# Three layer-norm normalizations moved from VectorE to ScalarE, and another order of the parts on every engine

## What was changed

The normalizations `c_norm`, `t_xn` and `l_norm` leave VectorE. ScalarE computes them as x·rs + nm, with the scale `rs` and the bias `nm = -mean·rs`. VectorE makes the negated mean in one 128x4 instruction each, GpSimd multiplies it by `rs` in another, and the epsilon is added from a constant tile. The 0.5 in the output gate's Tanh is put into the weights at the start, so that `rsh` is gone. On all engines the parts are in another order; in SyncE's list `c_gw1`, the second half of the broadcast into `W`, now stands ahead of `c_dr`. The preparation's semaphore counts grow with it (not shown), as do the declarations.

```diff
         ORDER = {
             "pe": order(
-                "x_exp0 x_exp1 t_y0 x_exp2 x_exp3 c_us0 x_sec0 x_exp4 x_exp5 t_y1 x_exp6 x_sec1 x_sec2 x_exp7 x_exp8 "
-                "c_us1 x_exp9 x_exp10 c_int0 c_head0 c_head1 c_head2 c_head3 c_head4 c_head5 x_sec3 c_head6 c_head7 "
-                "c_us2 x_exp11 x_exp12 c_int1 c_head8 c_head9 c_head10 c_head11 c_head12 c_head13 c_head14 c_head15 "
-                "c_us3 c_int2 c_head16 c_head17 c_head18 c_head19 c_head20 c_head21 x_sec4 c_head22 x_sec5 c_head23 "
-                "x_exp13 t_xnT c_int3 c_head24 c_head25 c_head26 c_head27 c_head28 c_head29 c_head30 c_head31 h_eT "
-                "x_exp14 f_enc0 h_proj0 f_enc1 h_proj1 f_enc2 f_enc3 x_exp15 h_proj2 f_s2c h_proj3 x_sec6 f_route "
-                "x_sec7 f_logit h_q x_c2s0 x_c2s1 x_c2s2 x_c2s3 f_gT h_gates x_dec0 h_carry h_k c_hoT h_back x_dec1 "
+                "x_exp0 x_exp1 t_y0 x_exp2 x_exp3 c_us0 x_sec0 x_sec1 x_exp4 x_exp5 t_y1 x_exp6 x_exp7 x_sec2 x_exp8 "
+                "x_exp9 c_us1 c_int0 c_head0 x_sec3 x_exp10 x_exp11 c_us2 x_sec4 c_head1 c_head2 c_head3 c_head4 "
+                "c_head5 c_head6 c_head7 x_sec5 c_int1 c_head8 c_head9 c_head10 c_head11 c_head12 c_head13 c_head14 "
+                "c_head15 c_us3 c_int2 c_head16 c_head17 c_head18 c_head19 c_head20 c_head21 c_head22 c_head23 h_eT "
+                "x_exp12 x_exp13 c_int3 c_head24 c_head25 c_head26 c_head27 c_head28 c_head29 c_head30 c_head31 t_xnT "
+                "h_proj0 x_exp14 h_proj1 f_enc0 f_enc1 f_enc2 h_proj2 f_enc3 h_proj3 x_exp15 f_s2c x_sec6 x_sec7 "
+                "f_route h_q f_logit x_c2s0 x_c2s1 h_gates x_c2s2 x_c2s3 h_k f_gT x_dec0 h_carry c_hoT h_back x_dec1 "
                 "h_ex h_sg"),
             "dve": order(
-                "x_exp0 x_exp1 l_st c_u0 c_u1 x_exp2 x_exp3 x_exp4 l_norm x_exp5 x_exp6 c_p0 x_exp7 x_exp8 c_u2 c_p1 "
-                "c_u3 l_sum x_exp9 x_exp10 t_y0 t_y1 c_u4 c_p2 c_u5 t_st c_u6 x_exp11 t_xn c_p3 x_exp12 t_xnT0 t_xnT1 "
-                "x_exp13 h_eT c_den h_proj0 h_proj1 c_hm x_exp14 x_exp15 h_proj2 f_s2c h_st h_proj3 x_out f_top "
-                "f_gate h_fi h_q f_gT h_F c_norm h_m h_dcin h_G h_ex x_dec0 c_hoT0 x_dec1 c_hoT1"),
+                "x_exp0 x_exp1 l_st x_exp2 x_exp3 c_u0 x_exp4 x_exp5 c_u1 c_p0 x_exp6 x_exp7 x_exp8 x_exp9 c_p1 c_u2 "
+                "c_u3 l_sum x_exp10 x_exp11 t_y0 c_u4 t_y1 c_u5 c_p2 t_st c_p3 c_u6 h_eT x_exp12 t_xnT0 t_xnT1 "
+                "h_proj0 c_den x_exp13 h_proj1 c_hm h_proj2 x_exp14 h_st x_exp15 f_s2c h_proj3 x_out h_fi f_top "
+                "f_gate f_gT h_q h_F h_m h_dcin x_dec0 h_G h_ex x_dec1 c_hoT0 c_hoT1"),
             "act": order(
-                "c_exp0 c_exp1 c_exp2 c_num0 c_exp3 c_num1 c_num2 t_xnT0 t_xnT1 h_eT c_num3 h_proj0 f_enc0 f_enc1 "
-                "f_enc2 f_enc3 h_proj1 h_proj2 h_proj3 f_route x_out x_c2s0 f_top x_c2s1 x_c2s2 x_c2s3 h_gates h_qbd0 "
-                "h_og h_k h_qbd1 h_qbd2 c_hoT0 h_dc c_hoT1 x_dec0 h_dec h_ex h_qbd3 x_dec1 h_sg"),
+                "c_exp0 l_norm c_exp1 c_exp2 c_num0 c_exp3 c_num1 c_num2 t_xn h_eT c_num3 t_xnT0 t_xnT1 h_proj0 "
+                "f_enc0 f_enc1 h_proj1 f_enc2 h_proj2 f_enc3 h_proj3 x_out f_route c_norm x_c2s0 x_c2s1 f_top h_gates "
+                "x_c2s2 x_c2s3 h_og h_k c_hoT0 c_hoT1 h_dc h_dec h_qbd0 h_ex x_dec0 x_dec1 h_qbd1 h_qbd2 h_qbd3 h_sg"),
             "pool": order(
-                "c_mask0 l_st c_bd1 c_mask1 c_qd c_bd2 l_gain c_mask2 c_mask3 c_bd3 c_bd4 c_bd5 c_bd6 t_st c_bd7 "
+                "c_mask0 l_st c_mask1 c_bd1 c_qd l_gain c_mask2 c_bd2 c_bd3 c_mask3 c_bd4 c_bd5 c_bd6 t_st c_bd7 "
                 "g_rows c_norm h_st h_vh h_wv"),
             "sync": order(
-                "c_gw0 c_dr c_gw1 l_store f_gs f_gates h_gd h_dw"),
+                "c_gw0 c_gw1 c_dr l_store f_gs f_gates h_gd h_dw"),
         }
...
             def c_norm(b, u, half):
-                pool.wait_ge(nrm.sem, nrm.at(b, 10))
+                pool.wait_ge(nrm.sem, nrm.at(b, 11))
                 pool.wait_ge(hn_ok.sem, hn_ok.at(b, 0))
                 pool.tensor_tensor(rs2[:], vareps2[:], mhalf[:], ALU.pow).then_inc(rs2_ok.sem, 1)
+                pool.wait_ge(rs2_ok.sem, rs2_ok.at(b, 1))
+                pool.tensor_tensor(nm2[:], nmu2[:], rs2[:], ALU.mult).then_inc(rs2_ok.sem, 1)
 
             def t_st(b, u, half):
-                pool.wait_ge(st3.sem, st3.at(b, 3))
+                pool.wait_ge(st3.sem, st3.at(b, 4))
                 pool.wait_ge(xn_ok.sem, xn_ok.at(b, 0))
                 pool.tensor_tensor(rs3[:], vareps3[:], mhalf[:], ALU.pow).then_inc(rs3_ok.sem, 1)
+                pool.wait_ge(rs3_ok.sem, rs3_ok.at(b, 1))
+                pool.tensor_tensor(nm3[:], nmu3[:], rs3[:], ALU.mult).then_inc(rs3_ok.sem, 1)
 
             def l_st(b, u, half):
-                pool.wait_ge(st4.sem, st4.at(b, 3))
+                pool.wait_ge(st4.sem, st4.at(b, 4))
                 pool.wait_ge(tn_ok.sem, tn_ok.at(b, 0))
                 pool.tensor_tensor(rs4[:], vareps4[:], mhalf[:], ALU.pow).then_inc(rs4_ok.sem, 1)
+                pool.wait_ge(rs4_ok.sem, rs4_ok.at(b, 1))
+                pool.tensor_tensor(nm4[:], nmu4[:], rs4[:], ALU.mult).then_inc(rs4_ok.sem, 1)
...
             def h_og(b, u, half):
 
-                act.wait_ge(fi_ok.sem, fi_ok.at(b, 1))
+                act.wait_ge(rs_ok.sem, rs_ok.at(b, 1))
                 act.wait_ge(kg_ok.sem, kg_ok.at(b, 4))
                 for c in range(NT):
-                    ins = act.activation(kg[:, c, 0:D], kg[:, c, 0:D], ACT.Tanh, scale=rsh[:, c:c + 1])
+                    ins = act.activation(kg[:, c, 0:D], kg[:, c, 0:D], ACT.Tanh, scale=rs[:, u, c:c + 1])
                 ins.then_inc(sg_ok.sem, 1)
...
+            def c_norm(b, u, half):
+                act.wait_ge(rs2_ok.sem, rs2_ok.at(b, 2))
+                for c in range(NT):
+                    ins = act.activation(hm[:, c, :], hm[:, c, :], ACT.Identity, bias=nm2[:, c:c + 1], scale=rs2[:, c:c + 1])
+                ins.then_inc(hn_ok.sem, 1)
+
+            def t_xn(b, u, half):
+                act.wait_ge(rs3_ok.sem, rs3_ok.at(b, 2))
+                act.wait_ge(hoT_t.sem, hoT_t.at(b, 2))
+                for c in range(NT):
+                    ins = act.activation(hm[:, c, :], h2[:, u, c, :], ACT.Identity, bias=nm3[:, c:c + 1], scale=rs3[:, c:c + 1])
+                ins.then_inc(xn_ok.sem, 1)
+
+            def l_norm(b, u, half):
+                act.wait_ge(rs4_ok.sem, rs4_ok.at(b, 2))
+                for c in range(NT):
+                    ins = act.activation(z[:, c, :], z[:, c, :], ACT.Identity, bias=nm4[:, c:c + 1], scale=rs4[:, c:c + 1])
+                ins.then_inc(tn_ok.sem, 1)
...
+            dve.memset(eps[:, 0], 1e-5).then_inc(prep, 1)
+            dve.memset(eps[:, 1], 1e-6).then_inc(prep, 1)
+            dve.memset(eps[:, 2], 4e-5).then_inc(prep, 1)
...
+            dve.tensor_scalar(wall[:, :, CO - CV:CF - CV], wall[:, :, CO - CV:CF - CV], 0.5, None, ALU.mult).then_inc(prep, 1)
...
-                dve.tensor_scalar(vareps[:], mv[:, :, 1], 1e-5, None, ALU.add).then_inc(st1.sem, 1)
+                dve.tensor_tensor(vareps[:], mv[:, :, 1], eps[:, 0], ALU.add).then_inc(st1.sem, 1)
 
             def h_fi(b, u, half):
 
                 dve.wait_ge(rs_ok.sem, rs_ok.at(b, 1))
-                dve.wait_ge(sg_ok.sem, sg_ok.at(b, 0))
-                dve.tensor_scalar(rsh[:], rs[:, u], 0.5, None, ALU.mult).then_inc(fi_ok.sem, 1)
...
-                dve.tensor_scalar(vareps2[:], mv2[:, :, 1], 1e-6, None, ALU.add).then_inc(nrm.sem, 1)
-
-            def c_norm(b, u, half):
-                dve.wait_ge(rs2_ok.sem, rs2_ok.at(b, 1))
-                for c in range(NT):
-                    ins = dve.tensor_scalar(hm[:, c, :], hm[:, c, :], mv2[:, c, 0:1], rs2[:, c:c + 1],
-                                            ALU.subtract, ALU.mult)
-                ins.then_inc(hn_ok.sem, 1)
+                dve.wait_ge(rs2_ok.sem, rs2_ok.at(b, 0))
+                dve.tensor_tensor(vareps2[:], mv2[:, :, 1], eps[:, 1], ALU.add).then_inc(nrm.sem, 1)
+                dve.scalar_tensor_tensor(out=nmu2[:], in0=mv2[:, :, 0], scalar=-2.0, in1=mv2[:, :, 0],
+                                         op0=ALU.mult, op1=ALU.add).then_inc(nrm.sem, 1)
...
-                dve.tensor_scalar(vareps3[:], mv3[:, :, 1], 1e-5, None, ALU.add).then_inc(st3.sem, 1)
-
-            def t_xn(b, u, half):
-                dve.wait_ge(rs3_ok.sem, rs3_ok.at(b, 1))
-                dve.wait_ge(hoT_t.sem, hoT_t.at(b, 2))
-                for c in range(NT):
-                    ins = dve.tensor_scalar(hm[:, c, :], h2[:, u, c, :], mv3[:, c, 0:1], rs3[:, c:c + 1],
-                                            ALU.subtract, ALU.mult)
-                ins.then_inc(xn_ok.sem, 1)
+                dve.wait_ge(rs3_ok.sem, rs3_ok.at(b, 0))
+                dve.tensor_tensor(vareps3[:], mv3[:, :, 1], eps[:, 0], ALU.add).then_inc(st3.sem, 1)
```

(65 more changed lines are left out.)

## The computation

```python
def _layernorm(x, axis=-1, eps=1e-05):
    m = jnp.mean(x, axis=axis, keepdims=True)
    v = jnp.var(x, axis=axis, keepdims=True)
    return (x - m) / jnp.sqrt(v + eps)
...
            h = jnp.moveaxis(hs, 0, 1).reshape(Bx, Sx, NH * DV)
            mu = jnp.mean(h, axis=-1, keepdims=True)
            var = jnp.mean((h - mu) ** 2, axis=-1, keepdims=True)
            h_norm = (h - mu) * jax.lax.rsqrt(var + EPS) * ln_w + ln_b
            h_out = jax.nn.sigmoid(o_preact) * h_norm
            y = h_out @ Wout.T
...
            spikes_enc = jax.nn.sigmoid(inputs_embeds @ enc_W + enc_b)
            flat = spikes_enc.reshape(b * s, H)
            cont = flat @ s2c_W + s2c_b
            logits = jnp.tanh(cont @ rW1 + rb1) @ rW2 + rb2
            ...
            h = jax.nn.relu(jnp.einsum('nm,emh->enh', cont, We1) + be1[:, None, :])
            expert_out = jnp.einsum('enh,ehm->enm', h, We2) + be2[:, None, :]
            output_flat = jnp.einsum('enm,ne->nm', expert_out, gates)
            spikes_moe = jax.nn.sigmoid(output_flat @ c2s_W + c2s_b).reshape(b, s, H)
            decoded = jax.nn.sigmoid(spikes_moe @ dec_W + dec_b)
            return _layernorm(decoded, ln_g, ln_b)
...
    h = _L0_tok_ref(x, ...)
    h = h + _L0_attn_ref(_layernorm(h, axis=-1), ...)
    h = h + _L0_ffn_ref(_layernorm(h, axis=-1), ...)
    return h
```

## Baseline

| | |
|---|---|
| time, median of 3 runs (lowest to highest) | 2336.54 us (2325.91 to 2343.37) |
| the profiled execution: time / span | 2339.31 us / 2337.5 us |
| mean granted TensorE clock | 0.953 |
| busy: TensorE / VectorE / GpSimd / ScalarE | 90% / 74% / 45% / 41% |
| transfers, mean | 65 GB/s |

### One profiled run, no edit

The page is one execution under the profiler, slowest core; times in us unless marked ns, Lnnn a source line. Parts: engine busy times, 40 slices in busy tenths (PEclk is TensorE's granted clock), DMA queues, the critical chain, the costliest instruction groups (busy, mean ns, idle before and its releaser), DMA issues.

```text
span 2337.5 us, 46633 instructions
## 1 busy us (share of the span) xinstructions
PE 2099.5 (90%) x14243; PEld 1394.1 (60%) x14243; DVE 1725.3 (74%) x4723; ACT 956.9 (41%) x2561; POOL 1046.8 (45%) x1166
## 2 busy tenths in 40 slices
PE   3579999999999999999999999999999999999986
PEld 2456656665665666566666666566666656665553
DVE  3456777777777778778777777877787887777754
ACT  0344444443344444344444434444434444443321
POOL 2443554445454434545444545543454554344311
PEclk8579999999999999999999999999999999999998
DMA  3112222211222221122222122222112222211211
GB/s 94 33 33 69 78 76 72 74 55 38 78 78 74 69 70 60 42 79 77 75 69 66 41 65 79 76 70 75 56 43 73 79 75 68 78 53 35 73 49 52
DMA packets 66524, 151.68 MB, mean 65 GB/s; under 512 B 12136, under 2 KB 46704, under 8 KB 62064
## 3 DMA queue, kind: packets, MB, share of 16 engines
q1 hardware_dynamic: 62192, 140.23, 18.9%
q0 software_dynamic: 4096, 8.40, 1.4%
HBM read 122.38 MB, written 26.21 MB: 64 GB/s over the span
## 4 chain that ended last, share of the span: by engine, by line
PE 61%; DVE 16%; issue 8%; DMA 5%; SPq 4%; ACT 2%; POOL 2%; DVEq 0%; POOLq 0%; ACTq 0%
PE Y L1267 9%; PE Y L1283 6%; PE X L269 6%; PE X L271 5%; PE X L270 5%; PE X L1227 5%; PE Y L1255 5%; DMA W<-gd 4%; PE X L1186 4%; DVE z L1038 3%; PE Y L1256 3%; SPq L370 3%; PE X L1176 3%; PE X L1167 2%; PE X L1161 2%
## 5 line engine op out<-in xcount | busy, mean ns | idle before, releaser
L1008 DVE SCALAR_TENSOR_TENSOR hid<-Y,be1n,gb 128x512 f32<-128x512 f32 x512 | 367.0, 744 | 123.2 <-PE Y L1256 110.7
L608 ACT ACTIVATE W<-W,acol 128x64 f32<-128x64 f32 x1024 | 258.0, 335 | 431.3 <-POOL W L494 431.3
L1267 PE MATMUL Y<-hid,we 128*64 128x512 f32 x1024 | 290.6, 649 | 91.3 <-DVE hid L1008 91.3
L1255 PE MATMUL Y<-conth,we 128*128 128x512 f32 x512 | 251.9, 492 | 20.2 <-issue 14.7
L494 POOL TENSOR_TENSOR W<-W,future 128x512 f32<-128x512 f32 x128 | 167.5, 1320 | 156.5 <-DMA W<-gd 156.5
L1283 PE MATMUL Y<-decw,hid 128*128 128x256 f32 x1024 | 234.5, 382 | 1.5 <-ACT hid L651 1.5
L507 POOL TENSOR_TENSOR cbd<-cst,blockmask 128x264 f32<-128x264 f32 x224 | 192.2, 863 | 58.5 <-PE X L1176 29.1
L1256 PE MATMUL Y<-contl,we 128*128 128x512 f32 x512 | 212.8, 416 | 0.0
L1283 PEld LDWEIGHTS Y<-decw,hid 128*128 128x128 f32 x1024 | 189.6, 190 | 26.7 <-ACT hid L651 2.5
L1186 PEld LDWEIGHTS X<-vh,W 128*64 128x64 f32 x4096 | 161.8, 142 | 73.1 <-issue 53.8
L1255 PEld LDWEIGHTS Y<-conth,we 128*128 128x128 f32 x512 | 103.4, 202 | 141.6 <-DVE hid L1008 70.4
(11 more groups left out here) (239 smaller groups left out, 4815.8 us busy)
## 6 DMA issues: line engine op xcount, KB each, us to landing
gb<-gs SPq DMA_DIRECT2D x32, 2048.0 KB, 7.1
W<-gd SPq DMA_DIRECT2D x128, 256.0 KB, 3.9
out<-z SPq DMA_DIRECT2D x32, 512.0 KB, 3.0
gdec<-dec SPq DMA_DIRECT2D x128, 64.0 KB
decT<-gdec SPq DMA_DIRECT2D x32, 256.0 KB, 3.1
e<-in_emb,idxs POOLq DMA_INDIRECT x128
W<-in_we SPq DMA_DIRECT2D x2, 512.0 KB
gb<-in_wall SPq DMA_DIRECT2D x1, 784.0 KB
```

Source lines behind the costliest of these rows:

```text
L608: ins = act.activation(W[:, c, h * L:(h + 1) * L], W[:, c, h * L:(h + 1) * L], ACT.Exp, bias=acol[:, c, h:h + 1], scale=-1.0)
L1008: dve.scalar_tensor_tensor(out=hid[:, ch % 4, :], in0=Y[ch % 2][:], scalar=be1n[:, ch:ch + 1], in1=gb[:, ch // 2, :], op0=ALU.max, op1=ALU ...
L1255: mm(Y[ch % 2][:], w, conth[:], start=True, stop=False)
L1267: mm(Y[2][x:x + M, :], we2[:, ch, :], hid[:, ch % 4, :], start=ch == 1, stop=j == NCH // 2 - 1).then_inc(w2_t.sem, 1)
```

## On the chip

The kernel now needs 2.9% less time.

| | before | after |
|---|---|---|
| time, median (lowest to highest) | 2336.10 us (2325.91 to 2343.37) | 2265.81 us (2259.26 to 2278.54) |
| ratio, 95% interval | | 0.9709, 0.9649 to 0.9768 |
| the profiled execution: time / span | 2339.31 / 2337.5 us | 2261.22 / 2259.4 us |
| busy: TensorE / VectorE / ScalarE / GpSimd | 2099.5 / 1725.3 / 956.9 / 1046.8 us | 2067.4 / 1485.5 / 1136.3 / 1066.4 us |
| mean granted TensorE clock | 0.953 | 0.955 |

The kernel is 70 us faster, 2.9%. The page's groups that answer to those shown of before are these (busy us, mean ns, idle before). Line 1287, the second expert product, is the old 1267; line 1275, the first one, is the old 1255; line 652 is the last normalization, now on ScalarE. What stands behind the last bar is the time that the engine sat idle just ahead of the group, and what ended it.

What follows compares the result with a forecast made beforehand. TensorE was taken to bound the kernel; 2.9 us of stall plus 0.9 us of clock less 0.5 us given back make 3.3 us a step, 106 us: 2230 us, between 2150 and 2315 us.

Steps and rivals of the forecast that it cites:

- a possible cost: Turn of the step: ScalarE's longer queue on TensorE's path costs 5 us a step against 3.8 us won, about 2375 us; slower 0.09.
- TensorE's stall ends when VectorE is rid of the last normalization: Expert chunk behind the last layer-norm: TensorE waits 2.53 us for it; waits for gated chunks are 2.9 us a step.
- 4.15 us for four instructions: Last layer-norm on VectorE: its four instructions hold the engine for 4.15 us, which the change takes off it.
- The stall: TensorE's waits for gated chunks, 91.3 us over the span: expected gain of 2.9 us a step.
- ScalarE's queue: mLSTM normalization ahead of c2s activations, three of four qbd copies behind the decoder's tanh: gives back some 0.5 us a step.
- Half of the clock's loss: In a 22 us stretch the granted clock averages 0.92, losing 1.8 us a step; about half, 0.9 us, was expected back.
- the new place of the second W broadcast: In SyncE's list: claimed to change little, since masks 2 and 3 stand behind the gain on GpSimd; no size given.
- ScalarE's price: Twelve normalization instructions a step on ScalarE: some 4.7 us more, from a 389 ns copy, on an engine busy 29.9 of 69 us.
- TensorE bounds the kernel: Whole step: TensorE is busy for 64.4 of 69 us and idles for 4.6 us.

## Looking back

### Why the time fell within the forecast and the reason was wrong

**The main cause.** The gain comes from the order of the parts, not from the normalizations. With the new order and the normalizations left on VectorE the kernel takes 2237.2 us against 2337.2 us before (ratio 0.958, 0.955 to 0.961); with the three on ScalarE and the old order it takes 2440.8 us (1.046); the change has both and takes 2265.8 us (0.971). The forecast was 2230 us, from 2150 to 2315 us. The time lies in that range, but 70 us were won where 106 us were forecast, and the mechanism behind the sum was not the one at work: the whole gain was put down to the load taken off VectorE, and the new order appeared in it only as a possible cost. That the time fell in the range is luck as far as the mechanism goes.

**The step that failed: that TensorE's stall ends when VectorE is rid of the last normalization.** The prediction read from the timeline that four instructions hold VectorE for 4.15 us, that the gated chunk behind them (an expert chunk that VectorE has multiplied by its gate for TensorE to use) comes late, and that TensorE waits 2.53 us for it. All that is so, and still taking the hold away won nothing. With that normalization alone moved to ScalarE, all lists otherwise as before, the kernel took 2349.4 us (1.004, 1.001 to 1.006): TensorE's wait for gated chunks ahead of the second expert product fell from 91.3 to 2.3 us, and the one ahead of the first product rose from 3.6 to 92.5 us. VectorE then came sooner to the final sum, which adds the residual to the last layer-norm, and waited there 87.7 us for GpSimd's gain and bias, 6.3 us before, in front of the next gated chunks. VectorE's list, not its load, was the tie: a wait for GpSimd stood in it ahead of work for TensorE. A row of the kernel before told it: GpSimd waited for the last normalization ahead of the gain for only 17.1 us in the whole run, so GpSimd had its own work until about then and could not have begun the gain much sooner.

**The step that was taken as a price: 4.15 us for four instructions.** Only some 1.6 us of that, four times 0.41 us, was VectorE's own work. With no GpSimd instruction beside it such an instruction took 0.41 us; beside one of GpSimd's masks or its query product it took 1.35 us, and cut to 2 of its 256 columns it still took 0.96 us on average. The Trainium skill, "SBUF — State Buffer", section "Who interferes with whom", says that a `tensor_scalar` of VectorE can run in a mode that takes a port pair shared with GpSimd, and that whichever issues first holds the pair for the whole instruction while the other fully blocks. The trace agrees: four instructions took 4.15 us, the four of GpSimd beside them 4.18 us.

**The two terms of the sum.** The stall was to give 93 us and ScalarE's queue to take back 16 us, which makes 77 us less waiting; TensorE's idle time fell by 46 us. Half of the clock's loss, 0.9 us a step, was to give 29 us. By the mean granted clock, 0.953 before and 0.955 after, it gave 8 us; TensorE's busy time for the same matmuls fell by 32 us, as much as its rows of the two expert products lost, and what made up the 24 us between these two figures was not traced. So the terms for waiting were too large by 31 us together, and whether the clock's was right is open. The new order by itself raises the mean clock to 0.977: between 400 and 1900 us it shows 1.00, where before it showed 0.98 and with the whole change 0.97. Over the whole run it has 41 us less idle time, and the clock accounts for some 58 us. With the new lists on TensorE, VectorE and ScalarE only, idle time was 229 us, nearly the 238 us of before, but the longest wait for a gated chunk was 2.8 us instead of 4.3 us, and the clock's loss fell from 110 to 64 us: nearly the same idle time, in shorter waits.

**What gave back the rest: the head of the loop, together with SyncE's list.** The prediction put the price of ScalarE's longer queue at 0.5 us a step, ahead of two groups of activations that TensorE needs at the end of a step. It did not reckon with the loop, whose body is two steps. In the changed kernel the step at the head of the loop takes 68.8 us and the other 64.4 us. At the head VectorE stands still for 5.33 us with no semaphore to wait for, TensorE for 2.00 and 1.80 us, and the clock then shows 0.51. VectorE's first gated chunk at the head comes 7.5 us behind TensorE's transpose of `ex` at the end of the step before it, and 2.3 us in the other step; with the normalizations on VectorE and the same order it is 4.3 us at the head, with the three on ScalarE and the old order 6.5 us, and 3.7 us before the change. Written out without a loop, the two placements take 2202.1 us (ScalarE) and 2204.0 us (VectorE), so the 29 us between them in the loop are not a load of ScalarE's that counts in every step. The Trainium skill, "Runtime: NRT & Kernel Launch", section "Instruction fetch mechanics", says that a taken branch whose target is not in the window already fetched stalls the engine until a transfer has brought it. The trace agrees so far as it shows idle time of VectorE with nothing that ends it, 65.5 us ahead of the gated chunks in the loop and 0.5 us without it; a fetch itself is not seen in it. Why VectorE's comes latest where its list lacks the three normalizations is not shown.

**That the new place of the second W broadcast (`c_gw1` in SyncE's list, now ahead of `c_dr`) changes little was wrong for the kernel as changed, and true with the normalizations on VectorE.** The prediction looked at the masks, which stand behind the gain on GpSimd, and not at the transfer of the decay tile `decT`, which now comes behind the broadcast and which GpSimd's query product, ahead of the gain, needs. With SyncE's list put back the changed kernel takes 2232.2 us instead of 2265.8 us, and GpSimd's wait for `decT` falls from 24.1 us to nothing. With the normalizations on VectorE putting it back changes nothing (2234.7 against 2237.2 us), although there GpSimd waited 46.9 us for `decT` with the new list. So the loss of 29 us from the normalizations needs both the loop and SyncE's new list: taking away either one ends it. The reason for this interplay stays open; the wait for `decT` alone does not give it. Nor does the delay at the head alone: with SyncE's list put back the first gated chunk at the head still comes 7.3 to 8.8 us behind the transpose of `ex`.

**ScalarE's price was mis-sized.** It was taken from a copy without scale and bias tensors, 389 ns. The twelve instructions of a step took 588 to 590 ns each. Neighbours overlap, so ScalarE was busy with them for 198.7 us over the run, where twelve copies of 389 ns in 32 steps make 149 us. The Trainium skill, "ScalarE: Activation LUTs", section "What ACT_TABLE_LOAD costs", says that an activation with immediate scale and bias takes 186 ns and 0.833 ns an element, and 93 ns more for each of the two when it is a column in memory; an estimate from that page is 585 ns for 256 elements. The trace has 588 ns.

**What was right.** The change was faster, TensorE bounds the kernel (busy for 92% of the span after, 90% before), and much of the gain lies in the waits for gated chunks and in the lower clock behind them.

**What stays open.** Of the 100 us of the order, 60 us belong to the lists of TensorE, VectorE and ScalarE, 42 us to GpSimd's and none that can be measured to SyncE's. How GpSimd's list wins its part is not settled: that it keeps the normalization free of its own work is not the way, since the mean was 754 ns without and 702 ns with the new list. The parts moved in the first three lists were not tried one by one, so which move wins the 60 us is open. The kernel before was not written out without its loop, so what the order wins there is not known. For the run with the normalizations alone one place in ScalarE's old list was tried for each; a better one could cost less than 104 us. With the new order the three were in no run measurably faster on ScalarE than on VectorE.

### What to carry to other kernels

In a kernel whose engines run fixed lists, time taken off an engine may be worth nothing, so find the next wait in its list first: here it was a sum that waits for GpSimd, ahead of work that TensorE needs. When a change has two parts, time each by itself; here one lost 104 us and the other won 100 us. A duration on VectorE that is a multiple of its own minimum is to be laid beside GpSimd's timeline before it is counted as work.

### What the runs showed of the hardware

- A `tensor_scalar` of 128x2 on VectorE took 279 ns at the least and 959 ns on average; one of 128x256, in the same place of the list, 400 ns at the least and 1026 ns on average. Of the latter, those with no GpSimd instruction beside them took 0.41 us, those beside a 128x264 `tensor_tensor` of GpSimd 0.84 us, and those beside a 128x512 one 1.35 us.
- A loop of 13 rounds cost the changed kernel 64 us against the same steps written out (2265.8 to 2202.1 us), and the kernel with the new order and the normalizations on VectorE 33 us (2237.2 to 2204.0 us). VectorE's first instruction with work came later at the head than in the other step, by 1.5 us in the kernel before and by 5.2 us in the changed one.
- Almost the same idle time of TensorE, 238 and 229 us, came with a mean granted clock of 0.953 and of 0.972; the longest wait for a gated chunk was 4.3 us in the first and 2.8 us in the second.
